# Moments of odd blocks on ScalarE, the gate as long products, and memsets begun behind the centring, in a four-stage transformer tower

### What is the reference?

```python
h = tok(x, domain_map, emb_table, W_exp, W_proj)
h = h + attn0(layernorm(h), ...)
h = h + ffn0(layernorm(h), ...)
h = h + attn1(layernorm(h), ...)
h = h + ffn1(layernorm(h), ...)

def layernorm(x, eps=1e-05):
    m = mean(x, -1); v = var(x, -1)
    return (x - m) / sqrt(v + eps)

def ffn0(x, gate_w, gate_b, sw1, sb1, sw2, sb2, w1, b1, w2, b2):
    shared = gelu(t @ sw1 + sb1) @ sw2 + sb2
    probs = softmax(t @ gate_w + gate_b)
    topk_p, topk_i = top_k(probs, 2)
    combine = zeros((T, 8)).at[arange(T)[:, None], topk_i].set(topk_p)
    y_e = gelu(t @ w1[e] + b1[e]) @ w2[e] + b2[e]      # for each expert e
    return sum_e(combine[:, e] * y_e) + shared
```

### Which lines change?

Three things are changed. At the end of each attention VectorE takes the moments of the even blocks only; ScalarE takes those of the odd blocks by two activations that sum over the row (the mean divided by 16, then the squared difference), after loading the square root's table, and VectorE multiplies the eight means by 16. In the first FFN the gate is made with its 16 columns as the stationary operand and 512 tokens moving, four chunks, each copied by ScalarE and turned back by TensorE; ScalarE's two exponentials stand before the second hidden chunk, the table's products stand before that chunk too, and its low parts are cut in steps 1 and 2 of the expert pipeline. In the second attention GpSimd's memsets of shift and v wait for the last centring.

```diff
@@ -448,6 +448,7 @@
         lt = Space(nc, late, "a0b")
         o = [lt.sb(f"o{i}", [P, NG, P]) for i in range(2)]
         ot_hi, ot_lo = lt.sb("ot_hi", [P, T], F32R), lt.sb("ot_lo", [P, T], F32R)
+        root = lt.sb("root", [P, 1])
 
         w_in = [sp.sem(f"w_in{i}") for i in range(2)]
         wv_in, wv_hi_ok, wv_lo_ok = sp.sem("wv_in"), sp.sem("wv_hi_ok"), sp.sem("wv_lo_ok")
@@ -463,6 +464,7 @@
         valued, inv_ok, o_ok = sp.sem("valued"), sp.sem("inv_ok"), sp.sem("o_ok")
         o_turned, ot_hi_ok, ot_lo_ok = sp.sem("o_turned"), sp.sem("ot_hi_ok"), sp.sem("ot_lo_ok")
         out_made, out_added = sp.sem("out_made"), sp.sem("out_added")
+        even_taken, moments = sp.sem("even_taken"), sp.sem("moments")
         block = ctx.enter_context(nc.Block())
 
         def run(engine, unit):
@@ -661,6 +663,20 @@
                                        ACT.Identity, bias=bias[:, j // 4:j // 4 + 1]).then_inc(qk_copied, 1)
 
             run(act, unit)
+            act.activation(root[:], c["ident"][:, 0:1], ACT.Sqrt)
+
+            def moment(n, func, **more):
+                act.activation(prob[n % 2][:, 0:2, :].rearrange("p n c -> p (n c)"), h[:, n // 2 * 2 + 1, :], func,
+                               **more).then_inc(moments, 1)
+
+            for q in range(S // 2):
+                s = 2 * q + 1
+                act.wait_ge(out_added, 8 * PAIRS - 8 + q + 1)
+                wait(act, moments, 2 * q - 1)
+                moment(2 * q, ACT.Copy, scale=1.0 / (16 * F), accum_out=stats.mv[:, s, 0:1])
+                act.wait_ge(moments, 2 * q + 1)
+                moment(2 * q + 1, ACT.Square, bias=stats.mv[:, s, 0:1], scale=-1.0 / 16,
+                       accum_out=stats.mv[:, s, 1:2])
 
         @block.vector
         def _(dve):
@@ -685,8 +701,13 @@
             def rows_after(q, p):
                 if q >= 0:
                     dve.wait_ge(out_added, 8 * p - 8 + q + 1)
-                    for s in (2 * q, 2 * q + 1):
-                        stats.rows(dve, s)
+                    dve.bn_stats(stats.stats[:, 2 * q, :], h[:, 2 * q, :]).then_inc(even_taken, 1)
+                    if q >= 1:
+                        aggregate(q - 1)
+
+            def aggregate(q):
+                dve.wait_ge(even_taken, q + 1)
+                dve.bn_aggr(stats.mv[:, 2 * q, :], stats.stats[:, 2 * q, :])
 
             def unit(p, par, blk, project, project_vs, attend, finish):
                 if project:
@@ -744,6 +765,10 @@
 
             run(dve, unit)
             rows_after(S // 2 - 1, PAIRS)
+            aggregate(S // 2 - 1)
+            odd_means = stats.mv[:].rearrange("p (q two) m -> p q two m", two=2)[:, :, 1, 0]
+            dve.wait_ge(moments, S)
+            dve.tensor_single_scalar(odd_means, odd_means, 16.0, op=ALU.mult)
     sp.close()
 
 
@@ -810,10 +835,12 @@
         p_x, p_h = sp.ps("p_x", [P, BANK]), sp.ps("p_h", [P, BANK])
         p_t, p_y = sp.ps("p_t", [P, BANK]), sp.ps("p_y", [P, BANK])
         p_gate, p_tab = p_t, p_y
+        p_rows = [p_y, p_hid[0], p_y, p_hid[1]]
         stats.open(sp)
         with ExitStack() as early:
             el = Space(nc, early, "f0a")
             norm = Norm(sp, c, h, stats.mv, x_hi, x_lo, False, p_out + [p_h, p_x], whole=True, room=el)
+            gate_t = el.sb("gate_t", [2 * E0, T])
         with ExitStack() as middle:
             md = Space(nc, middle, "f0m")
             lane = md.sb("lane", [P, J, P], F32R)
@@ -834,6 +861,7 @@
         gate_in, small_in = sp.sem("gate_in"), sp.sem("small_in")
         const_ok, tri_ok = sp.sem("const_ok"), sp.sem("tri_ok")
         gate_hi_ok, gate_lo_ok = sp.sem("gate_hi_ok"), sp.sem("gate_lo_ok")
+        gate_made, gate_copied = sp.sem("gate_made"), sp.sem("gate_copied")
         logits_made, top_ok, exped = sp.sem("logits_made"), sp.sem("top_ok"), sp.sem("exped")
         choice, hot_ok, counted = sp.sem("choice"), sp.sem("hot_ok"), sp.sem("counted")
         place_ok, high_ok = sp.sem("place_ok"), sp.sem("high_ok")
@@ -965,18 +993,25 @@
 
         @block.tensor
         def _(pe):
-            def gate_logits(s):
-                if s == 0:
+            def gate_rows(cc):
+                toks = slice(cc * BANK, (cc + 1) * BANK)
+                if cc == 0:
                     pe.wait_ge(gate_lo_ok, 1)
-                pe.wait_ge(norm.lo_ok, s + 1)
-                toks = slice(s * P, (s + 1) * P)
-                both = p_gate[:, s * 2 * E0:(s + 1) * 2 * E0]
+                pe.wait_ge(norm.lo_ok, 4 * cc + 4)
+                wait(pe, gate_copied, cc - 1)
                 for k in range(K):
-                    pe.matmul(both, x_hi[:, k, toks], gate_cut[:, k, :], start=k == 0, stop=False,
+                    pe.matmul(p_rows[cc][0:2 * E0, :], gate_cut[:, k, :], x_hi[:, k, toks], start=k == 0, stop=False,
                               skip_group_check=True)
-                    mm = pe.matmul(both[:, 0:E0], x_lo[:, k, toks], gate_hi[:, k, :], start=False,
+                    mm = pe.matmul(p_rows[cc][0:E0, :], gate_hi[:, k, :], x_lo[:, k, toks], start=False,
                                    stop=k == K - 1, skip_group_check=True)
-                if s == S - 1:
+                mm.then_inc(gate_made, 1)
+
+            def turn_gate(cc):
+                pe.wait_ge(gate_copied, cc + 1)
+                for s in range(4 * cc, 4 * cc + 4):
+                    mm = pe.transpose(p_gate[:, s * 2 * E0:(s + 1) * 2 * E0], gate_t[:, s * P:(s + 1) * P],
+                                      c["ident"][0:2 * E0, 0:2 * E0])
+                if cc == CH - 1:
                     mm.then_inc(logits_made, 1)
 
             def hidden(cc, m):
@@ -1021,20 +1056,23 @@
                 mm.then_inc(table_made, 1)
 
             def beside(s):
-                if s >= 3:
-                    gate_logits(s - 3)
+                if s in (6, 10, 14):
+                    gate_rows((s - 6) // 4)
+                if s in (11, 15):
+                    turn_gate((s - 11) // 4)
 
             norm.tensor(pe, beside)
-            for s in range(S - 3, S):
-                gate_logits(s)
+            gate_rows(CH - 1)
+            for cc in range(2, CH):
+                turn_gate(cc)
             for m in range(K):
                 hidden(0, m)
             count_places()
             for b in range(2):
                 output(0, b)
+            make_table()
             for m in range(K):
                 hidden(1, m)
-            make_table()
 
             expert = {}
 
@@ -1099,22 +1137,30 @@
                 if s == 1:
                     act.wait_ge(gate_in, 16)
                     act.copy(gate_hi, gate[:]).then_inc(gate_hi_ok, 1)
+                if s in (8, 12):
+                    copy_gate((s - 8) // 4)
                 if s in (4, 7, 12):
                     cut((4, 7, 12).index(s))
 
+            def copy_gate(cc):
+                act.wait_ge(gate_made, cc + 1)
+                act.copy(gate_t[:, cc * BANK:(cc + 1) * BANK], p_rows[cc][0:2 * E0, :]).then_inc(gate_copied, 1)
+
             norm.scalar(act, beside)
+            for cc in range(2, CH):
+                copy_gate(cc)
             act.wait_ge(small_in, 80)
             act.copy(b2_hi[:], b2[:]).then_inc(b2_hi_ok, 1)
             for m in range(K):
                 gelu(0, m)
             for e in range(3, 5):
                 cut(e)
+            act.wait_ge(top_ok, 2)
+            act.activation(shifted[:], shifted[:], ACT.Exp).then_inc(exped, 1)
+            act.activation(weight[1][:], weight[1][:], ACT.Exp).then_inc(exped, 1)
             for m in range(K):
                 gelu(1, m)
             cut(5)
-            act.wait_ge(top_ok, 2)
-            act.activation(shifted[:], shifted[:], ACT.Exp).then_inc(exped, 1)
-            act.activation(weight[1][:], weight[1][:], ACT.Exp).then_inc(exped, 1)
 
             def cut_rows(t):
                 act.wait_ge(turned, t + 1)
@@ -1243,8 +1289,6 @@
             dve.tensor_scalar_add(expert_i[:], of_tile[:], 1.0).then_inc(expert_ok, 1)
             lanes(2)
             lanes(3)
-            for m in range(K):
-                cut_hid(1, m)
             dve.wait_ge(table_made, 1)
             chain(dve.tensor_copy(second[:], p_tab[:, 0:TABLE]))
             chain(dve.scalar_tensor_tensor(size[:], second[:], -1.0, second[:], ALU.mult, ALU.max))
@@ -1289,6 +1333,8 @@
                     .then_inc(y_ok, 1)
 
             def between(i):
+                if i in (1, 2):
+                    cut_hid(1, i - 1)
                 if i < NE - 5:
                     cut_w(5 + i)
                 if filler.get(i, ("",))[0] == "hidden":
@@ -1444,10 +1491,10 @@
                                          in_=hot[rows, :].rearrange("p (t c) -> p t c", t=S),
                                          compare_op=ALU.not_equal, fill=1.0, base=-D1,
                                          pattern=[[-1, S], [0, GB]], channel_multiplier=1))
+            pool.wait_ge(norm.xn_ok, S)
             for i in range(2):
```

(20 more changed lines are left out.)

### What does the profiler show before the change?

The page is one execution under the profiler, slowest core; times in us unless marked ns, Lnnn a source line. Parts: engine busy times, 40 slices in busy tenths (PEclk is TensorE's granted clock), DMA queues, the critical chain, the costliest instruction groups (busy, mean ns, idle before and its releaser), DMA issues. The chain is left out here.

```text
span 1480.7 us, 26272 instructions
## 1 busy us (share of the span) xinstructions
PE 1331.4 (90%) x9072; PEld 1158.8 (78%) x9072; DVE 923.8 (62%) x1960; ACT 649.9 (44%) x1226; POOL 492.7 (33%) x423
## 2 busy tenths in 40 slices
PE   6899999999687994689999847999999999999996
PEld 5689999998576773478887736888888888888885
DVE  4657878888886555758777875454444444445442
ACT  2344444444243444334444343455454544455542
POOL 4300000000025663400000025666655666666653
PEclk9999999999877998599999968999999999999998
DMA  4000000000143225200000062555544444554432
GB/s 136 18 8 15 9 15 8 0 1 1 56 145 103 87 81 157 61 15 2 1 1 2 1 203 73 108 107 114 107 103 99 99 99 103 103 103 100 105 53 29
DMA packets 51479, 97.45 MB, mean 66 GB/s; under 512 B 8705, under 2 KB 35842, under 8 KB 48962
## 3 DMA queue, kind: packets, MB, share of 16 engines
q0 software_dynamic: 29088, 45.91, 16.4%
q1 hardware_dynamic: 22306, 50.42, 10.5%
HBM read 68.12 MB, written 28.18 MB: 65 GB/s over the span
## 5 line engine op out<-in xcount | busy, mean ns | idle before, releaser
L2019 POOL DMA_INDIRECT out<-f_y,f_slot_i x128 | 211.5, 1653 | 184.1 <-ACT f_y L2139 157.9
L2010 POOL DMA_INDIRECT f_rows<-xn_rows,f_slot_i x128 | 138.5, 1082 | 61.2 <-issue 34.7
L2179 DVE TENSOR_TENSOR f_hid<-f_p_value,f_silu 128x512 f32<-128x512 f32 x128 | 88.2, 689 | 99.1 <-PE f_p_value L71 99.1
L71 PE MATMUL f_p_y<-f_w_hi,f_hid_hi 128*128 128x256 f32 x512 | 149.5, 292 | 0.0
L2128 ACT CAST f_hid_hi<-f_hid 128x512 fp32r<-128x512 f32 x128 | 79.5, 621 | 154.3 <-DVE f_hid L2179 154.3
L71 PE MATMUL f_p_y<-f_w_lo,f_hid_hi 128*128 128x256 f32 x512 | 143.3, 280 | 0.0
L71 PE MATMUL f_p_y<-f_w_hi,f_hid_lo 128*128 128x256 f32 x512 | 143.2, 280 | 0.0
L2184 DVE TENSOR_TENSOR f_hid_lo<-f_hid,f_hid_hi 128x512 fp32r<-128x512 f32 x128 | 88.8, 694 | 69.9 <-ACT f_hid_hi L2128 67.2
L912 POOL MEMSET f_tri_f<- 128x128 f32 x1 | 0.2, 205 | 329.0 <-POOLq L119 329.0
L71 PEld LDWEIGHTS f_p_y<-f_w_hi,f_hid_hi 128*128 128x128 f32 x512 | 96.2, 188 | 4.3 <-ACT f_y L2139 1.6
L71 PEld LDWEIGHTS f_p_y<-f_w_hi,f_hid_lo 128*128 128x128 f32 x512 | 97.6, 191 | 0.0
(11 more groups left out here) (400 smaller groups left out, 4007.0 us busy)
## 6 DMA issues: line engine op xcount, KB each, us to landing
f_w<-in_f_w SPq DMA_DIRECT2D x16, 1024.0 KB, 5.3
f_w<-in_f_w SPq DMA_DIRECT2D x16, 512.0 KB, 5.2
f_w_raw<-in_f_w SPq DMA_DIRECT2D x9, 512.0 KB, 4.7
a_w_raw<-in_a_w SPq DMA_DIRECT2D x8, 256.0 KB, 2.6
xn_rows<-f0a_ln_xn SPq DMA_DIRECT2D x4, 512.0 KB, 6.2
f_x_hi<-y_rows SPq DMA_DIRECT2D x8, 256.0 KB, 5.3
f_x_lo<-y_rows SPq DMA_DIRECT2D x8, 256.0 KB, 6.0
xn_rows<-router_ln_xn SPq DMA_DIRECT2D x4, 512.0 KB, 3.1
```

The lines of the kernel that those rows point to most:

```text
L71: mm = pe.matmul(out, lhs, rhs, start=first and n == 0, stop=last and n == len(pairs) - 1)
L2010: pool.indirect_dma_start(out=rows[cc][:, q, :], out_offset=None, in_=rows_d, in_offset=slots(e, HALF * cc + q)).then_inc(rows_in[cc], 16)
L2019: pool.indirect_dma_start(out=out_rows, out_offset=slots(e, b), in_=y[cc][:, q, :], in_offset=None, compute_op=ALU.add).then_inc(added[b], 16)
L2179: dve.tensor_tensor(hid[f % 2][:], p_value[f % 2][:], silu[f % 2][:], ALU.mult)\
```

### How fast was the old version?

| What | Before |
|---|---|
| median of 3 runs, lowest, highest | 1483.5 us, 1482.21, 1484.46 |
| the profiled execution, its span | 1482.41 us, 1480.7 us |
| busy: TensorE (PE), VectorE (DVE) | 1331.4 us (90%), 923.8 us (62%) |
| busy: ScalarE (ACT), GpSimd (POOL) | 649.9 us (44%), 492.7 us (33%) |
| first attention's last DVE instruction ends, norm of the first FFN starts | 398.3 us, 399.4 us |
| first FFN's last DVE instruction ends, norm of the second attention starts | 598.5 us, 599.7 us |
| second attention's last DVE instruction ends, norm of the second FFN starts | 852.8 us, 853.8 us |

### Did it help?

Faster: a run takes 0.52% less time than it did.

The changed kernel takes 1477.72 us (median of 6 executions, 1474.58 to 1478.20), the kernel before on the same chips 1484.91 us (1482.21 to 1487.81). The ratio is 0.9948, 95% interval 0.9935 to 0.9961: faster by 0.52%, about 7.7 us; the two medians differ by 7.2 us.

The account below looks back on a forecast made before the run. Stages run serially behind barriers, so each seam's last engine counts in full, VectorE at the attentions' ends. Gains of 5.3 + 1.5 + 0.8 = 7.6 us gave 1475.9 us, range 1471.0 to 1480.3 us.

Parts of the forecast that it names:

- the two ends: Ends of both attentions: odd blocks' moments on ScalarE and the early table load win 2.75 and 2.6 us, together 5.3 us.
- the memsets: Second attention's norm: memsets moved behind the centring give back about 2.2 us, 0.7 us returns, 1.5 us won.
- the gate: First FFN's norm: sixteen long products halve the work of 64 short ones that pace it; 0.8 us won after the tail.
- The pace of the attention's end: First attention's end: VectorE sets the pace; ScalarE at 1.1 us an odd block ends at 396.6 us, 1.7 us sooner.
- the second end gives 2.6 us with the table: Second attention's end: its tail has the same shape as the first's, so moments and table load win 2.6 us.
- The table load: Ahead of the square root: the 1.28 us load moves into ScalarE's idle time; VectorE's variance ran beside it, 1.05 us won.
- 0.7 us returns because the memsets run beside the weight's low part: Second attention: moved memsets run beside the weight's low part and ahead of the bias additions, giving back 0.7 us.
- The tail behind the last block: Gate, after the last block: a long product set at the lower clock (about 1.7 us), a copy (0.6), four turns (0.8).
- The table ahead of the hidden chunk changes nothing: First FFN: putting the table ahead of the second hidden chunk wins nothing, as VectorE waited for the table anyway.

### Why was the prediction right, and where single steps missed?

The forecast was 1475.9 us against 1483.5 measured before, 7.6 us less. Measured were 1477.72 against 1484.91 us, about 7.7 us by the ratio 0.9948. The main cause is the end of the two attentions: with the moments moved to ScalarE alone (and the root's table with them) the kernel took 1479.01 us against 1485.34 us, ratio 0.9959, and the stretches from the first added pair to the next norm's reciprocal fell from 14.15 to 10.93 us and from 13.79 to 10.71 us.

That the sum came out within 0.1 us of the ratio's figure (0.4 us of the medians') is luck in part. It was 5.3 us for the two ends, 1.5 us for the memsets and 0.8 us for the gate. Alone on the kernel before, the first gave 6.1 us by its ratio, the second 1.6 us (ratio 0.9989, interval 0.9978 to 1.0001), and the gate nothing that can be measured (ratio 0.9997). A term too small and a term too large nearly cancel.

**The pace of the attention's end.** The forecast had VectorE's additions and moments as the limit, and ScalarE as the next one at 1.1 us an odd block, 1.7 us won at the first end. The mechanism held: VectorE was through its own moments at 395.67 us and waited 0.49 us for ScalarE, at 1.03 us a block. The size was met by chance. From the first added pair to the variance 12.65 us became 10.92 us, 1.73 us less, but TensorE's clock during the output products was 1.00 in the one execution and 0.62 in the other, so that the second and third pair waited 0.59 and 0.22 us for TensorE. At 1.00, with the moments moved alone, the same distance was 10.45 us, 2.20 us less. The step "the second end gives 2.6 us with the table" was too small a term: it gave 3.08 us, of which 2.03 us are the moments.

**The table load.** The forecast took 1.05 us of the 1.28 us load at each end, because the variance ran beside it. Measured: 1.50 us became 0.47 us, 1.03 us at each end. With only this early load the kernel took 1483.37 us against 1484.95 us, ratio 0.9985 (0.9971 to 0.9999). A third of the gain at the seams is thus one instruction's place. The Trainium skill, ScalarE: Activation LUTs, section "What ACT_TABLE_LOAD costs", has 1283 ns for the load and 1380 ns more for a drain. The trace agrees on the load (1.28 us) and shows no such drain: in the kernel before, where ScalarE had stood idle for 14 us, the root started at 400.69 us, 0.01 us behind the load's end, and in the changed kernel, where the load started 0.01 us behind the end of a conversion, the root followed 0.02 us behind it.

**The memsets.** The forecast had 1.5 us in the sum, 2.2 us from centrings that are no longer held up less 0.7 us given back. The sum held: four kernels with the late memsets need 31.44 us on average from that norm's reciprocal to the next weights' low part, four without need 32.99 us, 1.55 us less. Both terms came out near their size, and both elsewhere than forecast. Up to the end of the value weights' low part 2.1 us are won, of which 1.5 us in the norm (15.19 us became 13.65 us on average) and 0.58 us in that low part. The step "0.7 us returns because the memsets run beside the weight's low part" has the wrong place: that instruction takes 0.68 us beside the memsets and took 1.26 us beside the bias additions. About 0.6 us returns behind it, 0.22 us before the first value bias is added and the rest during the value projection, where single executions differ by as much (9.98 to 10.66 us without the late memsets, 10.24 to 11.01 us with them). The Trainium skill, SBUF — State Buffer, section "Who interferes with whom", has VectorE's second pair of ports shared with GpSimd, held by a one-input operation in a two-port mode, while an operation with two inputs meets only a GpSimd instruction that reads. The durations fit both: the one-input centring took 1.64 us beside a memset and 0.41 us without, the two-input subtraction 0.68 us beside a memset, which only writes, and 1.26 us beside an addition, which reads.

**The gate.** The step that failed most is "0.8 us won, since sixteen long products halve the work that paces the norm". The products did shrink, but the way from the reciprocal to the logits fell only from 20.94 to 20.68 us. The pace passed from TensorE (1.19 us a block before) to VectorE's centring, which GpSimd's cuts of the weights hold up twice: 1.94 and 2.51 us in place of 0.40 us, with TensorE idle for 2.33 us behind the second. Those cuts also stood in the old norm, where a centring took 1.93 and 2.01 us, and TensorE's slower pace had hidden them: it was busy for 19.31 of the 19.70 us. With GpSimd's cuts begun only behind the last centring the same way took 19.12 us, and then ScalarE's wait of 2.24 us for a weight's DMA set the rest. The tail behind the last block was also priced too high: at the clock granted by then a set of four long products took 1.1 us and not 1.7 us, and four turns 0.42 us and not 0.8 us.

**The order of the table.** "The table ahead of the hidden chunk changes nothing" was true only of the execution that had been profiled. There TensorE had 0.87 of its clock and the table came 23.15 us behind the logits. In three other executions of the same program this took 24.8 to 25.1 us, at 0.63 to 0.64 of the clock, as the hidden chunk stood in the table's way. With the table first it was 23.16 and 23.17 us at 0.64 and 0.67, and 23.83 us at 0.57. In the changed kernel's profile the new order lost 1.13 us at the first gathered tile, where ScalarE takes the chunk first. With the order put back that loss was gone (6.65 us instead of 7.79 us), but the kernel took 1478.24 us, no less. With GpSimd's cuts late it was gone too (6.64 us), though the chunk still stood behind the table, as the clock rose within the chunk there. So both the gain and the loss of this order come and go with the clock. The first FFN's part alone, gate and order, made no difference that can be measured: 1484.42 us against 1485.34 us, ratio 0.9997 (0.9987 to 1.0006).

**What is not settled.** The tile pipeline of the first FFN took 129.4 to 133.1 us in four kernels that have the same program there, and this spread is larger than every single effect in that stage. It goes with the clock: over the whole stretch 0.95 was granted to the shortest, 0.93 to the two between and 0.91 to the longest. The longest had 0.61 in the pipeline's first 25 us, the three others 0.79; the kernel with the order put back had 0.62 and took 132.8 us. What sets the clock at this place was not tested.

### What carries over to other kernels?

At a seam between stages, ask which engines stand idle while one ends the stage: work split by blocks onto the idle one (here half the moments, 2.0 to 2.2 us an end) and a table load put into its idle time (1.03 us of its 1.28 us) shorten the stage directly. When the work of the pacing engine is halved, look for what its slowness had hidden, here two collisions of GpSimd with VectorE that swallowed the gain. An order on TensorE that looks free at the full clock may not be free at the half one, so the slack is read from several executions, and two profiles are compared stretch by stretch only where both were granted the same clock.

### What did the runs show of the hardware that was not expected?

- A gate product with only 16 (or 8) stationary columns and 512 moving ones starts 0.43 us after the one ahead of it at the lower clock (1.2 GHz) and 0.23 us at the higher (2.4 GHz), like a product with 128 stationary columns: 0.43 and 0.23 us in the hidden chunks.
- TensorE's clock rose within the changed kernel's norm: the second set of long products at 409.75 us still ran at 0.43 us each, and the third at 413.67 us, behind a stretch in which TensorE was busy for 4.17 of 4.26 us, at 0.23 us. The norm with the short products stayed at 0.50 of full speed throughout, although TensorE was busy for 19.31 of its 19.70 us.
- An activation that also sums over its row leaves an accumulator read of 0.19 us. When the next activation is ready it starts 0.09 us behind the read's start (read at 391.81 us, next activation at 391.90 us in the changed kernel), so the read costs ScalarE about 0.09 us.
- The same output products start 0.12 us apart where 1.00 of the clock was granted and 0.21 us apart at the lower level, and a seam of 14 us became 0.6 us longer by it.
